# Moving the expert-rank comparison one slot earlier in the second FFN's preparation

## The chip, the cores and the metric

The kernel runs on one core of one Trainium2 chip. The metric is device time in microseconds (us) of one execution; lower is better. A core has five engines with an instruction queue each, which the text calls PE (matrix multiply), DVE (vector), ACT (scalar), POOL (issues the indirect, index-driven transfers here) and SP (issues the plain transfers). Each queue runs in program order; queues meet only at semaphores. PEld is PE's loading of weights.

## The reference

The input `x` is 8 batches of 1024 tokens of 128 numbers. Three residual stages follow each other:

```python
x = x + 0.5 * ffn(layernorm(x))      # first FFN
x = x + attention(layernorm(x))
x = x + 0.5 * ffn(layernorm(x))      # second FFN, same weights

# ffn(x): 8 experts of width 176, of which each token uses 2, and one shared expert
scores = softmax(x @ gate_w.T)
_, idx = top_k(scores + gate_b, 2)           # the two experts of a token
rw     = zeros.at[token, idx].add(scores[idx])
h      = silu((x @ w1[e] + b1[e]) * (x @ w3[e] + b3[e]))
y      = sum_e rw[e] * (h @ w2[e] + b2[e])
z      = (silu((x @ sw1 + sb1) * (x @ sw3 + sb3))) @ sw2 + sb2
return y + z

# attention(x), n = 1024 tokens of a batch
v, gate = split(silu(xn @ W_hidden + b_hidden))      # 256 wide each
q, k    = two affine copies of silu(xn @ W_qk + b_qk)
out     = (relu(q @ k.T / n) ** 2 @ v) * gate @ W_out + b_out
```

All arithmetic is 32 bit. The products that need it are done as three products of a high and a low part ("split" operands, a name with `_h` and one with `_l`).

## The kernel before, in words

Everything is laid out by a schedule that is computed before the instructions are written (`schedule()`, line 118). It is a list of slots; a slot holds named stages, and `run()` (line 186) walks the slots once for each engine and writes what that engine has to do in each stage. So the order of the stages in the list is the order of the instructions in each queue, and a stage moved from one slot to another moves only within the queues that have work in it.

**Preparation of an FFN** (`prep`, one for each batch; i = 0 to 7 for the first FFN, i = 8 to 15 for the second). The tables `PREP[0]` and `PREP[1]` (line 90) give the slot of each step for the two FFNs. The steps: layer norm statistics (`stats0`, `stats1`), normalization and transposes (`turn`, `split`), gate products (`logits`), softmax, `order` (scores plus bias, then all differences between two experts' scores, 128 x 512, line 1065), `rank` (each difference compared with a margin, line 1070, then summed to the rank of each expert, line 1074), `select` and `prefix` (who goes where), `place` (the target rows `idx`, line 1111, after which POOL scatters the tokens, line 1364). Beside it stands the shared expert: `third_a` (PE) and `third` (ACT copies it to `sa`, line 772), `first_a` (PE, lines 509 to 511), `times_a` (DVE multiplies the two, line 1129), `rest` (PE, the last 48 columns), `third_b` (ACT, line 784, to `sbf`), `act_a` (ACT, line 788), `times_b` (DVE, line 1133), `act_b`, `down`, `residual`.

The code of the two DVE steps that change places, shortened:

```python
elif name == "rank":
    dve.wait_ge(route.sem, route.n)
    v.tensor_tensor(diff, diff, least, ALU.is_ge).then_inc(*route.up())
    dve.wait_ge(route.sem, route.n)
    v.tensor_reduce(rk, diff, AX.X, ALU.add).then_inc(*route.up())
elif name == "times_a":
    dve.wait_ge(third.free, third.freed)
    dve.wait_ge(u.full, u.filled)          # first_a's product from PE
    v.tensor_tensor(sa[:], u.t[:], sa[:], ALU.mult).then_inc(u.free, 1)
```

**Attention** is 8 batches of 16 slots. A score block (b, m) is a PE product into the PSUM buffer `rp0`; ACT turns it into relu and squares (lines 898, 900, 901), and DVE makes the low part `a_l` (stage `part`, line 952); PE then does two `value` stages for it, which wait for `a_l`. The products of other stages, `rest`, `first_a`, `qk` and so on, use the PSUM buffer `rp1`, one after the other: each waits until DVE or ACT has emptied the buffer of the one before. `qk` of the next batch (line 693) follows `rest`, so it waits for `times_b`. `times_g0` (line 1324) multiplies the first half of the attention output by the gate and frees the accumulators.

**Where they meet.** The preparation i = 8 + b starts 20 slots after attention batch b, so it lies inside the attention of batches b + 1 and b + 2. The steps in question of preparations 8 to 13 fall within attention, those of 14 and 15 within the second FFN's expert stage. In attention, slot 5 of a batch's 16 holds, for DVE, in this order: `times_a`, `rank`, `part` (b, 3), `split0` of the next batch. The order on DVE within a slot is set by `vector_order()` (line 216), which puts `times_a` first and `part` and the splits last; expert stages (`exp`) come ahead of all.

**Second FFN's experts** (`exp`, f = 1) work on tiles of 256 tokens: load by SP (line 1475), transpose, ACT copies (lines 808, 817), DVE low part `es_l` (line 1215) and product `u` (line 1230), activation, second product, DVE scaling (line 1247), and POOL scatters each result in two transfers (line 1388). After the last scatter the results are loaded, added and stored (lines 1505, 1275, 1277, 1509).

Of the kernel before, what the change touches and what calls it, by code (L numbers as in the profile page):

```python
# [67 lines left out]
def make_groups():  # L68
    out, k = [], 0
    for f in range(2):  # L70
        tile = 0
        for batches in GROUPS[f]:
# [19 lines left out]
         third=11, shift=11, first_a=11, silu=12, times_a=12, rest=12, third_b=13, act_a=13, softmax=13, times_b=13,  # L92
         act_b=14, order=14, rank=15, down=15, select=16, residual=16, prefix=17, place=18,
         weights=19),
    dict(stats0=0, stats1=2, rstd=4, root=5, norm0=7, turn0=8, norm1=8, split0=9, turn1=10, split1=11, logits=12, shift=13,
         silu=14, third_a=15, softmax=15, order=16, third=16, first_a=16, times_a=17, rank=17, rest=18, select=18, prefix=18,
         weights=18, act_a=19, third_b=19, times_b=19, place=20, act_b=21, down=23, residual=24, second=25),
]
TABLE = [1, 6]
# [1482 lines left out]
```

## Time and profile before

| | |
|---|---|
| median of 3 runs | 1133.99 us (1132.8 to 1135.37) |
| profiled execution, its own time | 1135.6 us |
| span of the profiled execution | 1133.8 us |
| PE busy | 969.5 us (86%) |
| DVE busy | 798.7 us (70%) |
| ACT busy | 642.5 us (57%) |
| POOL busy | 547.0 us (48%) |

The span runs from the first to the last instruction of the profile; the time of the execution has 1.8 us more around it. The shares of busy time are means over stages that have different limits, so they tell little of a change in one of them.

### The profile page before, as it was taken

What the parts mean: (1) busy time and instruction counts of PE and PEld (TensorE: products, weight loads), DVE (VectorE), ACT (ScalarE), POOL (GpSimd) and SP (SyncE); (2) the same over time, 40 slices, a digit from 0 to 9 for tenths busy, and PEclk for the clock granted to TensorE, in tenths of its full rate; (3) what the DMA queues carried; (4) which work ended last, traced back from release to release, by engine and by line L of the source; (5) the groups of instructions that cost most, each with busy time, mean ns of one, the idle gap of its engine ahead of it and who ended that gap; (6) DMA issues with size and microseconds to landing.
All of it is one profiled execution on the core that took longest, in us unless ns stands there. A gap on an engine that the chain in (4) does not pass through costs nothing.

```text
span 1133.8 us, 20999 instructions
## 1 busy us (share of the span) xinstructions
PE 969.5 (86%) x6008; PEld 864.9 (76%) x6008; DVE 798.7 (70%) x2461; ACT 642.5 (57%) x1219; POOL 547.0 (48%) x552
## 2 busy tenths in 40 slices
PE   2676579989999899999999999999998988799940
PEld 2556468989998777777878787878787888699940
DVE  5777868774578577798878787876666765455853
ACT  3222135555776678675758586867454555477720
POOL 1077754442177527770605050505042677777772
PEclk9787789999999999999999999999999999899985
DMA  9311222334355211110101010101212233433765
GB/s 373 115 47 49 80 87 82 99 111 146 118 165 158 89 35 45 47 47 1 37 3 37 3 34 5 34 6 34 62 36 62 78 91 93 123 110 108 237 196 186
DMA packets 65150, 98.24 MB, mean 87 GB/s; under 512 B 14000, under 2 KB 48432, under 8 KB 64368
## 3 DMA queue, kind: packets, MB, share of 16 engines
q1 hardware_dynamic: 47760, 61.34, 17.4%
q0 software_dynamic: 17280, 35.56, 9.7%
q8 instruction: 54, 0.88, 0.3%
q14 instruction: 56, 0.46, 0.1%
HBM read 51.36 MB, written 49.48 MB: 89 GB/s over the span
## 4 chain that ended last, share of the span: by engine, by line
PE 66%; DVE 15%; issue 7%; ACT 4%; POOL 3%; DMA 2%; SPq 2%; POOLq 0%; DVEq 0%; ACTq 0%
PE rp L509 5%; PE rp L511 5%; PE rp L510 5%; PE accs L509 4%; PE accs L511 4%; PE accs L510 4%; PE rp L623 4%; PE rp L625 3%; PE rp L624 3%; PE rp L567 3%; POOL ys L1388 3%; PE rp L568 3%; PE rp L613 3%; PE m L719 3%; PE accs L641 2%
## 5 line engine op out<-in xcount | busy, mean ns | idle before, releaser
L1364 POOL DMA_INDIRECT xs<-xn,idx x256 | 259.8, 1015 | 390.2 <-DVE idx L1111 289.3
L1409 POOL DMA_INDIRECT yg<-ys,row x128 | 132.9, 1038 | 112.2 <-DMA ys<-yo 67.5
L1388 POOL DMA_INDIRECT ys<-v_lf,ids x156 | 150.9, 967 | 64.9 <-issue 44.8
L1215 DVE TENSOR_TENSOR es_l<-rp,es_h 128x256 fp32r<-128x256 f32 x156 | 65.8, 422 | 122.3 <-ACT u L817 118.5
L898 ACT ACTIVATE ua<-rp 128x1024 f32<-128x1024 f32 x64 | 65.5, 1024 | 122.0 <-PE rp L511 120.8
L623 PE MATMUL rp<-wb,es_h 128*128 x312 | 115.7, 371 | 8.3 <-issue 6.9
L509 PE MATMUL accs<-a_h,v_h 128*128 128x512 f32 x256 | 106.1, 414 | 11.5 <-DVE a_l L952 7.7
L808 ACT ACTIVATE es_h<-rp 128x256 fp32r<-128x256 f32 x156 | 59.6, 383 | 97.8 <-PE rp L625 95.7
L511 PE MATMUL accs<-a_l,v_h 128*128 128x512 f32 x256 | 102.8, 402 | 0.0
L510 PE MATMUL accs<-a_h,v_l 128*128 128x512 f32 x256 | 102.4, 400 | 0.0
L625 PE MATMUL rp<-wb,es_h 128*128 x312 | 101.9, 327 | 0.0
L624 PE MATMUL rp<-wb,es_l 128*128 x312 | 101.2, 324 | 0.0
L952 DVE TENSOR_TENSOR a_l<-ua,a_h 128x1024 fp32r<-128x1024 f32 x64 | 78.1, 1220 | 30.9 <-ACT ua L901 30.3
L1230 DVE TENSOR_TENSOR u<-rp,u 128x352 f32<-128x352 f32 x156 | 81.9, 525 | 9.8 <-ACT u L817 1.9
L567 PE MATMUL rp<-sd,sa 128*128 128x128 f32 x256 | 56.0, 304 | 26.4 <-ACT sbf L792 17.6
L613 PE MATMUL rp<-const,xld 128*128 128x128 f32 x312 | 61.5, 279 | 19.2 <-DMA xld<-xs 9.0
L640 PE MATMUL accs<-wd,ht 128*128 x364 | 71.0, 277 | 2.1 <-ACT ht L825 2.1
L817 ACT ACTIVATE u<-rp 128x352 f32<-128x352 f32 x156 | 71.5, 458 | 1.0 <-PE accs L511 1.0
L623 PEld LDWEIGHTS rp<-wb,es_h 128*128 128x128 f32 x312 | 59.8, 192 | 14.8 <-issue 14.7
L641 PE MATMUL accs<-wd,ht 128*128 x364 | 70.6, 276 | 0.0
L509 PEld LDWEIGHTS accs<-a_h,v_h 128*128 128x128 f32 x256 | 49.0, 192 | 26.5 <-DVE a_l L952 12.2
L900 ACT ACTIVATE a_h<-ua 128x1024 fp32r<-128x1024 f32 x64 | 67.9, 1060 | 2.0
(211 smaller groups left out, 2798.1 us busy)
## 6 DMA issues: line engine op xcount, KB each, us to landing
xld<-xs SPq DMA_DIRECT2D x78, 130.0 KB
xld<-xs SPq DMA_DIRECT2D x78, 128.0 KB
ys<-yo SPq DMA_DIRECT2D x78, 128.0 KB
yz<-ys SPq DMA_DIRECT2D x32, 256.0 KB, 4.3
X<-x SPq DMA_DIRECT2D x8, 512.0 KB, 16.7
xs<-xn,idx POOLq DMA_INDIRECT x256
out<-X SPq DMA_DIRECT2D x16, 256.0 KB
ys<-v_lf,ids POOLq DMA_INDIRECT x156, 2.4
```

The lines of the kernel that those rows point to most:

```text
L509: mm(o, ah, bh, start=start, stop=False)
L510: mm(o, al, bh, start=False, stop=False)
L511: return mm(o, ah, bl, start=False, stop=stop)
L567: mm(tile(u.t, t), tile(sa, t), tile(sd, 0), start=True, stop=False)
L613: last = nc.tensor.transpose(u.t[:, at:at + P], xld[n % 4][:, k * width:k * width + P], ident)
L623: mm(o, xh, wb[:, bass.ds(w, UP)], start=True, stop=False)
L624: mm(o, xl, wb[:, bass.ds(w, UP)], start=False, stop=False)
L625: last = mm(o, xh, wb[:, bass.ds(w + W_UL, UP)], start=False, stop=True)
L641: last = mm(tile(u.t, k), tile(ht[n % 2], 2), wd[:, bass.ds(w + W_B + k * D, D)], start=False, stop=True)
L1364: gp.indirect_dma_start(out=xs[g.k], out_offset=at, in_=xn_tile(i, t, g.width), in_offset=None)\
L1388: gp.indirect_dma_start(out=ys[TILES[f][m][0].k], out_offset=at, in_=tile(leaving(m), k), in_offset=None)\
L1409: gp.indirect_dma_start(out=yg[:, at % 4, q, j, :], out_offset=None, in_=ys[g.k], in_offset=place)\
```

## The change

In `PREP[1]` the step `rank` goes from slot 17 to slot 16, and in the table's order it stands in front of `times_a`. The first FFN's table `PREP[0]` is not touched. On DVE, the only engine with work in `rank`, its two instructions then follow `order`, ahead of `stats0` of the next preparation (4 instructions of statistics) and of `times_a` with its wait for `first_a`. No instruction is added or removed, in any of the eight preparations.

```diff
@@ PREP[1] @@
-         silu=14, third_a=15, softmax=15, order=16, third=16, first_a=16, times_a=17, rank=17, rest=18, select=18, prefix=18,
+         silu=14, third_a=15, softmax=15, order=16, third=16, first_a=16, rank=16, times_a=17, rest=18, select=18, prefix=18,
```

## Rows read from the trace of the kernel before

**Rows 1.** Chain that ended last, share of the span by engine.

```profile
PE 66%; DVE 15%; issue 7%; ACT 4%; POOL 3%; DMA 2%; SPq 2%; POOLq 0%; DVEq 0%; ACTq 0%
```

**Rows 2.** Busy by stretch, two attention periods (PE, PEld, DVE, ACT, POOL, PEclk, DMA, GB/s).

```profile
527.60:584.70 57.10, 54.13 (x294) 45.28 (x293) 45.57 (x137) 40.34 (x46) 17.23 (x16) 1.00 0.06 20
584.70:641.80 57.10, 56.04 (x304) 47.27 (x303) 45.58 (x131) 40.65 (x47) 17.41 (x16) 1.00 0.06 19
```

**Rows 3.** Timeline around preparation 9's rank: start, duration, what [idle before].

```profile
584.75 1.23 DVE L1129 TENSOR_TENSOR sa<-rp,sa 128x1024 f32<-128x1024 f32 x1 [4.18 <-PE rp L511]
585.89 0.68 DVE L1070 TENSOR_TENSOR diff<-diff,const 128x512 f32<-128x512 f32 x1
...
587.03 0.39 PE L511 MATMUL rp<-q_l,k_h 128*128 128x512 f32 x1
...
587.21 1.22 DVE L952 TENSOR_TENSOR a_l<-ua,a_h 128x1024 fp32r<-128x1024 f32 x1
...
588.48 0.50 PE L509 MATMUL accs<-a_h,v_h 128*128 128x512 f32 x1 [1.06 <-DVE a_l L952]
```

**Rows 4.** Timeline behind it, on ACT, DVE and PE.

```profile
589.48 1.04 ACT L901 ACTIVATE ua<-ua 128x1024 f32<-128x1024 f32 x1
...
590.60 0.60 ACT L853 ACTIVATE ax_h<-m 128x512 fp32r<-128x512 f32 x1
...
591.10 1.05 ACT L788 ACTIVATE sa<-sa 128x1024 f32<-128x1024 f32 x1
...
592.17 1.03 ACT L784 ACTIVATE sbf<-rp 48x1024 f32<-48x1024 f32 x1
...
593.61 1.21 DVE L1133 TENSOR_TENSOR sbf<-rp,sbf 48x1024 f32<-48x1024 f32 x1
...
594.68 0.39 PE L511 MATMUL rp<-q_l,k_h 128*128 128x512 f32 x1
...
594.97 0.47 PE L509 MATMUL rp<-ax_h,ws_h 128*128 128x512 f32 x1
```

**Rows 5.** Timeline of preparation 8, the same places.

```profile
525.43 1.23 DVE L1129 TENSOR_TENSOR sa<-rp,sa 128x1024 f32<-128x1024 f32 x1 [3.00 <-PE rp L511]
...
532.88 1.02 ACT L784 ACTIVATE sbf<-rp 48x1024 f32<-48x1024 f32 x1
...
535.48 1.21 DVE L1133 TENSOR_TENSOR sbf<-rp,sbf 48x1024 f32<-48x1024 f32 x1
...
536.83 0.47 PE L509 MATMUL rp<-ax_h,ws_h 128*128 128x512 f32 x1 [1.17 <-DVE sbf L1133]
```

**Rows 6.** Timeline of preparation 13, the same places.

```profile
823.18 1.04 ACT L788 ACTIVATE sa<-sa 128x1024 f32<-128x1024 f32 x1
...
824.32 1.02 ACT L784 ACTIVATE sbf<-rp 48x1024 f32<-48x1024 f32 x1
...
827.93 0.47 PE L509 MATMUL accs<-a_h,v_h 128*128 128x512 f32 x1 [0.65 <-DVE gate L1324]
```

**Rows 7.** Timeline of preparation 14, in the expert stage.

```profile
865.94 0.42 DVE L1215 TENSOR_TENSOR es_l<-rp,es_h 128x256 fp32r<-128x256 f32 x1 [1.65 <-ACT u L817]
...
870.27 0.46 ACT L817 ACTIVATE u<-rp 128x352 f32<-128x352 f32 x1
...
871.27 0.42 DVE L1215 TENSOR_TENSOR es_l<-rp,es_h 128x256 fp32r<-128x256 f32 x1
...
875.46 0.50 PE L509 MATMUL rp<-xt_h,sbw_h 128*128 128x512 f32 x1 [1.94 <-DVE u L1230]
...
883.76 0.95 POOL L1364 DMA_INDIRECT xs<-xn,idx  x1 [5.53 <-DVE idx L1111]
```

**Rows 8.** POOL's waits, 884 to 1114 us, largest kind (us in total, times, longest).

```profile
POOL ys L1388 <- issue: 43.9, 144, 0.3
```

**Rows 9.** Busy time by stretch: the same PE work in preparations 14 and 15 (columns as in Rows 2).

```profile
875.46:880.01 4.55, 4.55 (x17) 4.06 (x18) 1.25 (x2) 1.09 (x2) 1.91 (x2) 0.62 0.25 76
934.25:937.25 3.00, 3.00 (x17) 2.72 (x18) 0.52 (x2) 1.87 (x2) 2.38 (x3) 1.00 0.43 110
```

## The prediction

> **What bounds the kernel now.** I read the chain that ended last first: PE holds 66% of it, DVE 15%, POOL 3% [rows 1]. Two regimes are mixed in this. Next, busy time by stretch: in attention PE is the pacer. In the period from 584.70 us PE is busy 56.04 of 57.10 us, at full clock, while DVE is busy 45.58 and ACT 40.65 [rows 2]; the periods of preparations 10 and 11 have the same figures to 0.1 us. The missing 1.06 us is one wait, and the timeline names it: at 588.48 PE waits for `a_l` of DVE [rows 3]. In the expert stage POOL becomes the pacer. Its waits from 884 us on are the 0.3 us between two of its own instructions, whichever line they are put down to [rows 8], with one exception: at 883.76 it has waited 5.53 us for `idx` of preparation 14 [rows 7]. From there to its last scatter it never waits for data. So a gain before 883.8 us reaches the end in full, if it reaches `idx` of preparation 14, and a gain after it is worth nothing. Preparation 15, whose rank comes later, drops out of the sum, in either direction.
>
> **The change, part by part.** Nothing is added or removed. On DVE two instructions pass four statistics instructions and `times_a`; they issue no DMA, and PE, ACT, POOL and SP have no work in the stage, so no other queue changes. From the start of the comparison to the start of `a_l` the pair takes 587.21 − 585.89 = 1.32 us of DVE [rows 3].
>
> *Its new place.* DVE is idle for 4.18 us ahead of `times_a` in preparation 9 and 3.00 us in preparation 8 [rows 3, 5], waiting for PE's `first_a`, which needs nothing from the pair; the pair goes in there at no cost. Its cost without that cover would be the same 1.32 us, ahead of `times_a`. The comparison now stands directly behind the difference that it reads, which before it never did; I take the own wait as nothing, with 0.4 us as the upper bound (well over half of its 0.68 us). VectorE: DVE Perf Modes of the Trainium skill says, under "The DRAIN you can't avoid", that a vector instruction is followed by a flush of about its duration less 266 ns, whatever the semaphores do. By that the pair would take some 0.4 us more here, and the sum below would be 0.1 us smaller, in preparation 14 alone; in this trace the comparison takes 0.68 us and comparison and sum together 1.32 us up to the next start [rows 3], and the sum too reads what the instruction before it wrote, so I find no such addition.
>
> *Its old place, preparation 9.* `a_l` follows `times_a` directly and starts at 585.89 instead of 587.21. It ends at 587.11. PE's last product before it began at 587.03 [rows 3]; the next product on another buffer starts 0.29 us after the last one's start (594.97 behind 594.68 [rows 4]), so PE is ready at 587.32, and 588.48 − 587.32 = 1.2 us are gone. What is late next? `qk`, on PE at 594.97, needs the buffer that `times_b` empties, and `times_b` ends at 593.61 + 1.21 = 594.82 [rows 4]: it was just in time. `times_b` needs ACT's `third_b`, and ACT's work there hangs on the score block that PE finished before its wait, so it does not move with the rest. ACT's instruction at 589.48 stays; it ends at 590.52. The one at 591.10 shows that ACT starts an instruction 0.10 us before the end of the one before (590.60 + 0.60), so its successor could start at 590.42 and starts at 590.60. That hole is what can be won: 0.18 us. `act_a` and `third_b` follow back to back, so `third_b` ends at 592.17 − 0.18 + 1.03 = 593.02. `times_b` starts at 593.06 instead of 593.61: 0.55 us earlier, not 1.2 us, and `qk` with it. The rest of the saved wait comes back as a PE wait of some 0.7 us ahead of `qk`. Behind `qk` PE, DVE and ACT all follow with 0.55 us or more. Preparations 9 to 12 have this pattern: 4 × 0.55 = 2.2 us. Bounds for one of them: 0.07 us (as in preparation 13, below) and 1.2 us (the whole wait).
>
> *Preparation 8.* Here DVE also has the last combining steps of the first FFN, and it works without a hole from `a_l` to `times_b` at 535.48, while ACT's `third_b` is done at 532.88 + 1.02 = 533.90 [rows 5]. PE waits 1.17 us for `times_b` [rows 5]. All of it moves by the full 1.32 us, since 534.16 is still behind 533.90. Value 1.32 us; bounds 0.5 and 1.32.
>
> *Preparation 13.* No next batch to split, so ACT is closer: `act_a` at 823.18 follows ACT's square without a hole, `third_b` starts at 824.32 [rows 6]. From 591.10 to 592.17 the same two are 1.07 us apart [rows 4], so `third_b` can start at 824.25. `times_b` follows it, and `times_g0`, for which PE waits at 827.93 [rows 6]. Gain 0.07 us.
>
> *Preparation 14.* In its new place the pair stands ahead of a tile's `es_l` at 865.94, which has 1.65 us of idle before it [rows 7]: 1.32 us fit, with 0.3 us to spare. In its old place it held up `es_l` at 871.27; ACT's copy for it ended at 870.27 + 0.46 = 870.73 [rows 7], so it can start at 870.78, 0.49 us earlier. DVE then works without a hole to the `u` for which PE waits at 875.46, and from there the chain runs to `idx` and to POOL at 883.76 [rows 7]. Gain 0.49 us; bounds 0 and 0.49.
>
> *Sum.* 1.32 + 2.2 + 0.07 + 0.49 = 4.1 us. The profiled execution took 1135.6 us (span 1133.8 and 1.8 around it) and would take 1131.5. It lies 1.6 us above the median of the runs, so against the median the forecast is 1133.99 − 4.1 = 1129.9 us. The bounds of the parts give gains of 0.85 to 6.7 us.
>
> **Rivals.** A difference within 0.2% (2.3 us) is about what a measurement of this kernel cannot tell from no change.
>
> *The whole wait is won.* If ACT's `third_b` were not in the way, preparations 9 to 12 would give 1.2 us each: 1.32 + 4.8 + 0.07 + 0.49 = 6.7 us, 1127.3 us. For it: PE is busy in all the rest of the period [rows 2]. Against it: the ACT instructions from 589.48 to 593.20 with no hole above 0.2 us [rows 4].
>
> *Third block first.* The hole of 0.18 us on ACT is not there (the transposes that it waits for don't move), and preparations 9 to 12 give 0.07 us each as 13 does: 1.32 + 0.28 + 0.07 + 0.49 = 2.2 us, 1131.8 us. Against it: the transposes follow the `value` stage that loses its wait.
>
> *Nothing arrives.* Something in the 70 us between the last attention period that I followed and 883.8 us, or POOL before it, absorbs the gain: 1134.0 us. For it: POOL is the pacer at the end [rows 8]. Against it: POOL waits 5.53 us for DVE there [rows 7].
>
> *Slower: the clock.* After PE's wait of 1.94 us at 875.46 its granted clock fell, mean 0.62 in the stretch, that is to 1.2 GHz for most of it, and the work that takes 3.00 us at full clock took 4.55 [rows 7, 9]: 1.55 us for one fall. The change moves a wait of PE to the place ahead of `qk`, some eight microseconds further on. If the clock fell there in five preparations, 7.75 − 4.1 = 3.6 us are lost: 1137.6 us; three falls are where the gain is gone. Against it: preparation 8's period has PE's waits at both places and shows a clock of 1.00 [rows 2, 5]. TensorE: Matmul & The Clock Gate of the Trainium skill, under "The HAM clock gate", has it that the low clock is the default and that activity releases it; by that rule more waiting in one place can cost the clock, and this trace agrees for 875.46.
>
> *The same fall goes away.* The wait of 1.94 us shrinks to 1.45 and PE's clock stays up there, as it did in preparation 15 [rows 9]: 4.1 + 1.55 = 5.6 us, 1128.4 us.
>
> **How the numbers follow.** Chances: the forecast 0.56, the whole wait 0.10, third block first 0.12, nothing arrives 0.12, slower by the clock 0.05, a fall less 0.05. Predicted: 1129.9 us. The range of 8 in 10 reaches from the whole wait, 1127.3 us, to third block first, 1131.8 us with the 0.5 us by which medians of such runs scatter: 1127.2 to 1132.3 us. Outside lie nothing arrives and the slower case, 0.17 together. Faster by over 0.2%, that is below 1131.7 us: the forecast with nearly all of its 0.56, the whole wait, a fall less, and nearly half of third block first: 0.74. Within 0.2%: nothing arrives and the rest: 0.21. Slower: 0.05.
>
> **What would show it.** In the profile after: in preparations 8 to 13 PE's wait for `a_l` of 1.06 us gone, and the idle of DVE ahead of `times_a` shorter by 1.3 us. In 9 to 12 a new wait of PE of 0.7 us for `sbf` of line 1133, and periods of about 56.5 us in place of 57.1. In 8 the wait of 1.17 us for `sbf` unchanged. `es_l` in front of preparation 14's `times_a` still waiting for ACT. POOL's long wait for `idx` ending some 4.1 us earlier and no wait for data after it. I am wrong if periods shorten by 1.2 us (ACT not in the way), if they don't shorten, or if POOL still starts at 883.8 us.

## The result, and the profile after

| | before | after |
|---|---|---|
| median of 22 runs | 1136.32 us (1132.8 to 1141.21) | 1131.97 us (1129.88 to 1136.46) |
| span of the profiled execution | 1133.8 us | 1130.3 us |

Ratio after to before: 0.9966, 95% interval 0.9954 to 0.9979, that is 3.9 us less (2.4 to 5.2). A second series of the same kernel gave 0.9975 (0.9957 to 0.9993). The change makes the kernel faster, by about a third of a per cent.

The move as the DVE timeline of the profile after has it, preparation 9 (start us, duration us, what, idle before). It answers to [rows 3]:

```profile
577.52 0.69 DVE L1065 TENSOR_TENSOR diff<-bi 128x512 f32<-128x512 f32 x1
578.25 0.69 DVE L1070 TENSOR_TENSOR diff<-diff,const 128x512 f32<-128x512 f32 x1
578.98 0.69 DVE L1074 TENSOR_REDUCE rank<-diff 128x64 f32<-128x512 f32 x1
579.58 0.86 DVE L919 BATCH_NORM_STATS2 st<-X 128x6 f32<-128x128 f32 x4
583.16 1.23 DVE L1129 TENSOR_TENSOR sa<-rp,sa 128x1024 f32<-128x1024 f32 x1 [2.71 <-PE rp L511]
584.30 1.21 DVE L952 TENSOR_TENSOR a_l<-ua,a_h 128x1024 fp32r<-128x1024 f32 x1
```

The pair takes 579.58 − 578.25 = 1.33 us; the idle ahead of `times_a` has shrunk from 4.18 to 2.71 us, by that and by about 0.12 us that the comparison waits for its own input: it starts 0.73 us after the difference, where in the profile before the statistics, which read nothing of it, started 0.61 us after it. `a_l` stands directly behind `times_a`. On PE the wait for `a_l` is gone. What the same stretch shows further on, in the timeline of ACT, DVE and PE after, to be laid beside [rows 4]:

```profile
587.90 1.05 ACT L901 ACTIVATE ua<-ua 128x1024 f32<-128x1024 f32 x1
...
588.85 0.57 ACT L853 ACTIVATE ax_h<-m 128x512 fp32r<-128x512 f32 x1
...
589.32 1.05 ACT L788 ACTIVATE sa<-sa 128x1024 f32<-128x1024 f32 x1
...
590.39 1.02 ACT L784 ACTIVATE sbf<-rp 48x1024 f32<-48x1024 f32 x1
...
591.45 1.22 DVE L1133 TENSOR_TENSOR sbf<-rp,sbf 48x1024 f32<-48x1024 f32 x1 [0.65 <-ACT sbf L784]
...
592.81 0.47 PE L509 MATMUL rp<-ax_h,ws_h 128*128 128x512 f32 x1 [0.65 <-DVE sbf L1133]
```

Four ACT instructions follow each other with none of the long idle marks; DVE now waits for the last of them, and PE for DVE. More than half of what `a_l` gave is back as a wait ahead of `qk`. The period, in the table by stretch (columns as in [rows 2]), is 56.5 in place of 57.1 us:

```profile
583.20:639.70 56.50, 55.85 (x305) 47.20 (x304) 45.74 (x131) 40.49 (x47) 17.42 (x16) 1.00 0.06 20
```

Preparations 13 and 14 on PE, in the profile after (answering to the last row of [rows 6] and the fourth of [rows 7]), and POOL's last wait for data:

```profile
824.11 0.47 PE L509 MATMUL accs<-a_h,v_h 128*128 128x512 f32 x1 [1.89 <-DVE gate L1324]
...
825.54 0.63 PE L510 MATMUL accs<-a_h,v_l 128*128 128x512 f32 x1
825.97 0.63 PE L511 MATMUL accs<-a_l,v_h 128*128 128x512 f32 x1
...
872.66 0.50 PE L509 MATMUL rp<-xt_h,sbw_h 128*128 128x512 f32 x1 [1.47 <-DVE u L1230]
873.00 0.39 PE L510 MATMUL rp<-xt_h,sbw_l 128*128 128x512 f32 x1
...
879.40 0.96 POOL L1364 DMA_INDIRECT xs<-xn,idx  x1 [3.98 <-DVE idx L1111]
```

The granted clock behind the wait in preparation 13, in the table by stretch, is 0.50:

```profile
825.50:827.40 1.90, 1.90 (x6) 1.47 (x5) 1.60 (x8) 0.76 (x1) 1.59 (x2) 0.50 0.12 39
```

So products 0.43 us apart and 0.63 us long are products at 1.2 GHz; at 2.4 GHz they are 0.23 or 0.24 us apart and 0.39 or 0.40 us long (the second profile of this kernel, further below, shows them at the same place). A fall of PE's clock that was behind the wait of 1.94 us in preparation 14 [rows 7, 9] is gone, and a new one is there, in preparation 13. POOL's wait ends at 879.40 in place of 883.76 us; its last scatter starts at 1109.57 instead of 1113.83 us:

```profile
1109.57 0.96 POOL L1388 DMA_INDIRECT ys<-v_lf,ids  x1 [0.30 <-issue]
```

The best measure of each step is the distance between equal instructions of the two profiles, as it leaves out where a profile's clock starts. From one `times_a` to the next (line 1129, start to start, us):

| preparations | before | after | difference | predicted |
|---|---|---|---|---|
| 8 to 9 | 59.32 | 57.98 | −1.34 | −1.32 |
| 9 to 10 | 57.10 | 56.56 | −0.54 | −0.55 |
| 10 to 11 | 57.12 | 56.58 | −0.54 | −0.55 |
| 11 to 12 | 57.11 | 56.56 | −0.55 | −0.55 |
| 12 to 13 | 61.42 | 60.88 | −0.54 | −0.55 |
| 13 to 14 | 51.31 | 52.70 | +1.39 | −0.07 |

Both profiles have a fall of PE's clock between 12 and 13, so it cancels in that row. Other profiles have none there, or a longer one (last experiment).

### The profile page after: what moved, and what is told of

The parts are those of the page before. It is cut to its first block, busy times and chain, and to the rows that moved or that the text cites. A ratio compares the mean times of both kernels' runs of the same rounds, so it can differ in the third digit from the quotient of the medians.

```text
span 1130.3 us, 20999 instructions
## 1 busy us (share of the span) xinstructions
PE 970.1 (86%) x6008; PEld 866.2 (77%) x6008; DVE 800.2 (71%) x2461; ACT 642.0 (57%) x1219; POOL 545.6 (48%) x552
## 4 chain that ended last, share of the span: by engine, by line
PE 67%; DVE 13%; issue 7%; ACT 6%; POOL 2%; DMA 2%; SPq 2%; POOLq 0%; DVEq 0%; ACTq 0%
PE rp L509 5%; PE rp L510 4%; PE rp L511 4%; PE accs L509 4%; PE rp L623 4%; PE accs L511 4%; PE accs L510 4%; PE rp L625 4%; PE rp L624 4%; PE rp L567 3%; PE rp L568 3%; PE rp L613 3%; PE accs L641 3%; PE accs L640 3%; PE m L719 3%
## 5 line engine op out<-in xcount | busy, mean ns | idle before, releaser
L825 ACT ACTIVATE ht<-accs 128x384 f32<-128x384 f32 x91 | 44.7, 491 | 42.5 <-PE m L641 27.6
```

## The experiments

Each kernel was compared with the kernel before, run on the same chip. Milestones come from one profile each.

**The change in parts.** A set of preparations takes the new table and the others the old:

```diff
-        steps = PREP[i // B]
+        steps = EARLIER if i in MOVED else PREP[i // B]
```

`MOVED` is (8,), (9, 10, 11, 12) and (15,); `EARLIER` is the changed table.

> The rank is moved in preparation 8 alone. My theory (the freed 1.32 us of DVE reaches the first FFN's tail of combining steps in full, because DVE works without a hole up to times_b there): preparation 9's times_a, and with it everything up to POOL's wait for preparation 14's idx, 1.3 us earlier; time 1.3 us less (0.11%). Rival, that ACT's third block limits preparation 8 too: 0.5 us or less.

Measured: 8 to 9 takes 57.97 us (−1.35), all periods after it 57.1 as before. Ratio 0.9991 (0.9977 to 1.0004), which agrees with 1.3 us but does not tell it from nothing. PE still waits 1.17 us ahead of `qk` in preparation 8: everything moved together, as DVE is the limit there.

> The rank is moved in preparations 9 to 12 alone. My theory: each attention period with it 0.55 us shorter (56.6 in place of 57.1 us), together 2.2 us at times_a of preparation 13, and a PE wait of 0.6 to 0.7 us ahead of qk in each; time 2.2 us less (0.19%). Rival, the whole wait is won: 1.2 us each, 4.8 us. Rival, third block first: 0.07 us each, 0.3 us.

Measured: 8 to 9 takes 59.30 us; the periods are 56.53, 56.58 and 56.55 us and 12 to 13 takes 60.85; together 2.24 us less. Ratio 0.9978 (0.9959 to 0.9997). The wait ahead of `qk`, in this kernel's PE timeline, where lines lie 4 lower:

```profile
594.60 0.47 PE L513 MATMUL rp<-ax_h,ws_h 128*128 128x512 f32 x1 [0.66 <-DVE sbf L1137]
```

Both rivals for these four, 1.2 us and 0.07 us each, are out.

> The rank is moved in preparation 15 alone, which lies behind the point from which POOL works without waiting for data. My theory: the expert tile behind times_a starts 0.5 us earlier on DVE, POOL's last scatter and the end stay where they were; 0.0 us. Rival, that the engines other than POOL still set the end there: 0.5 us less.

Measured: from the start of `idx` of preparation 14 to POOL's last scatter 230.67 us, 230.63 us before. Ratio 0.9984 (0.9965 to 1.0003). The move in 15 is worth nothing, as POOL does not wait there.

**The wait alone.** The pair goes behind `a_l` and the split, so that only `a_l`'s delay is removed:

```diff
-LATE = ("times_b", "split_v0", "split_v1")
+LATE = ("times_b", "split_v0", "split_v1", "rank")
+    if name == "rank" and stage[1] < B:
+        return 2
```

> The rank keeps its slot in the second FFN but stands behind the attention's low part a_l and the split, not in front of them, so a_l is freed of it without any use being made of DVE's idle time ahead of times_a. My theory (what is won is DVE time between times_a and times_b, and the wait that is left ahead of qk takes back what a_l wins): PE's wait of 1.06 us for a_l is gone, a wait of about 1.2 us for times_b stands ahead of qk in preparations 9 to 12, in preparation 8 that wait grows from 1.2 to 2.4 us, and the time does not change (0 us, at most 0.3). Rival, that the gain is a_l's earlier start alone: as large as the change's own, 3.5 to 4.5 us.

Measured: distances 59.30, 57.11, 57.13 and 57.14 us, none shorter. The wait for `a_l` is gone and this one stands in its place in preparation 9 (PE timeline of this kernel):

```profile
597.34 0.47 PE L511 MATMUL rp<-ax_h,ws_h 128*128 128x512 f32 x1 [1.13 <-DVE sbf L1135]
```

Ratio 0.9986 (0.9967 to 1.0005); one of the ten executions took 3332 us, and nothing recorded shows why. In preparation 8 I had the place wrong: the wait ahead of `qk` stays at 1.1 us, and the rest of what `a_l` gave, 0.9 us, is a new wait for `sel`, which needs the rank. Freeing the instruction for which PE was seen to wait is worth nothing here by itself; the gain comes from the idle time ahead of `times_a`, into which 1.33 us of DVE work went.

**What limits behind the change.** ACT's two instructions of the shared expert change places in slot 19, once on top of the change and once alone:

```diff
-         weights=18, act_a=19, third_b=19, times_b=19, place=20, ...
+         weights=18, third_b=19, act_a=19, times_b=19, place=20, ...
```

> On top of the change, ACT does the third block's copy before the activation of the first part (both in the same slot), so the copy starts about 1.06 us earlier. My theory (behind the change ACT's queue, these two instructions in it, sets when times_b and with it qk can start): the wait of 0.65 us ahead of qk in preparations 9 to 12 goes, their periods shrink from 56.57 to about 55.9 us, preparation 13 wins 0.85 us, preparation 8 nothing (DVE limits it); 3.4 us less than the change, 7.3 us less than before (ratio 0.9936). Rival, that DVE itself, with its work from a_l to times_b, limits the periods: no more than 0.2 us each, ratio 0.996.

> The same exchange on ACT, but the rank left where it was before. My theory (before the change times_b started when DVE was free, not when ACT was done): periods of preparations 9 to 12 stay at 57.1 us, preparation 13 wins 0.2 us; 0.2 us in all. Rival, that ACT's order alone was the limit: as much as with the rank moved, 0.65 us a period and more.

Measured on top of the change: periods of 55.83, 55.84 and 55.81 us, 13 to 14 50.32 us, ratio 0.992 (0.990 to 0.994), median 1127.45 us against 1135.0. In its period PE has no wait left (table by stretch):

```profile
583.90:639.70 55.80, 55.80 (x305) 47.26 (x304) 45.71 (x131) 40.53 (x47) 17.41 (x16) 1.00 0.06 20
```

and in its timeline `times_b` starts straight behind DVE's own work, 0.25 us after the copy:

```profile
590.20 1.02 ACT L784 ACTIVATE sbf<-rp 48x1024 f32<-48x1024 f32 x1
...
590.87 0.68 DVE L952 TENSOR_TENSOR ax_l<-m,ax_h 128x512 fp32r<-128x512 f32 x1
...
591.47 1.21 DVE L1133 TENSOR_TENSOR sbf<-rp,sbf 48x1024 f32<-48x1024 f32 x1
```

Measured for the exchange alone: periods 57.11, 57.09 and 57.12 us, 13 to 14 51.21 us, as without it (the 0.2 us expected there did not come), ratio 1.0011 (0.9997 to 1.0024). In preparation 14 the exchange costs 0.4 us: from `times_a` to `idx` it takes 13.28 us in place of 12.84, and on top of the change 12.83 in place of 12.41. So before the change DVE set `times_b` and ACT's order was free; behind it ACT's order sets it. Each move frees what the other needs: 0.55 us a period with the rank alone, nothing with the exchange alone, 1.28 us with both.

**Is the cover real?** On top of the change the summing is repeated:

```diff
                     dve.wait_ge(route.sem, route.n)
-                    v.tensor_reduce(rk, ...).then_inc(*route.up())
+                    for _ in range(3 if i >= B else 1):
+                        dve.wait_ge(route.sem, route.n)
+                        v.tensor_reduce(rk, ...).then_inc(*route.up())
```

> On top of the change, the summing of the ranks is done three times in place of once in each preparation of the second FFN: 1.4 us more of DVE work in the place to which the rank was moved. My theory (idle DVE time covers it, 2.9 us of it left in preparation 9, 1.7 in 8): periods of preparations 9 to 12 stay at 56.57 us to 0.05 us; only in preparation 14, where 0.3 us of cover are left, PE and idx are 1.1 us late. Rival, that DVE time costs wherever it stands: 1.4 us for each preparation, 9 us in all.

Measured: distances 57.99, 56.52, 56.58 and 56.54 us, as with the change. In preparation 9 the idle ahead of `times_a` shrinks from 2.71 to 1.22 us (DVE timeline of this kernel):

```profile
582.32 2.13 DVE L1076 TENSOR_REDUCE rank<-diff 128x64 f32<-128x512 f32 x3
584.36 0.86 DVE L919 BATCH_NORM_STATS2 st<-X 128x6 f32<-128x128 f32 x4
586.44 1.23 DVE L1131 TENSOR_TENSOR sa<-rp,sa 128x1024 f32<-128x1024 f32 x1 [1.22 <-PE rp L511]
```

From 13 to 14 it takes 54.03 us, 1.33 us more than the change's first profile; both have a fall of the clock in that stretch. There the cover ends, 0.2 us from where I had it. The kernel was run once, 1137.54 us, which says nothing of so small a size.

**The falls of PE's clock in preparation 13.** The changed kernel three more times, and the change in all preparations but 13 twice (`MOVED = (8, 9, 10, 11, 12, 14, 15)`):

> The changed kernel once more, for a second profile and more time runs. My theory: milestones of preparations 8 to 13 as in the first profile to 0.1 us, while the places at which PE's clock falls differ around preparations 13 to 15, since nothing in the program sets them; each fall moves what follows by about 1.6 us. If the fall behind preparation 13 belongs to the change, it is there again and none at preparation 14. Ratio 0.9965, between 0.995 and 0.998.

> The rank is moved in every preparation of the second FFN but 13. My theory (in 13 the move wins 0.07 us and joins PE's two waits of 1.06 and 0.65 us into one of 1.9 us ahead of the second half's first value stage, behind which PE's clock has fallen in three of four profiles that have it and in none of the five that have the two): PE's waits in 13 are the two again, and its clock stays up behind them; preparations 8 to 12 as with the whole change; time at most 0.1 us more than the change where the clock falls in neither, 1.5 us less where it falls in the changed one; ratio about 0.996. Rival (the falls are scatter of each run): a fall behind 13 as often as with the change.

> The same kernel as the one before, a second profile. My theory: again two waits of 1.06 and 0.65 us in preparation 13 and no fall of PE's clock behind them. Rival: a fall in about every second profile.

> The changed kernel, a third profile. My theory: one wait of 1.9 us in preparation 13; a fall of PE's clock behind it is likelier than not (it was there in one of this kernel's two profiles, and in both of two other kernels with the same wait). If it is there, what follows is 1.6 us late. Rival: no more falls there than in the kernels with two short waits.

> The changed kernel, a fourth profile. As for the third: my theory says that a fall of PE's clock behind preparation 13's wait of 1.9 us is likelier than not, the rival that it is rare.

Measured: the distances from 8 to 12 are the same in all five to 0.1 us. The second profile has no fall in 13, where the fall was to be again if it belonged to the change. Without the move in 13, PE has its two waits again (PE timeline of the first's second profile, lines 4 lower):

```profile
817.24 0.50 PE L513 MATMUL accs<-a_h,v_h 128*128 128x512 f32 x1 [1.05 <-DVE a_l L956]
...
823.95 0.47 PE L513 MATMUL accs<-a_h,v_h 128*128 128x512 f32 x1 [0.64 <-DVE gate L1328]
824.26 0.39 PE L514 MATMUL accs<-a_h,v_l 128*128 128x512 f32 x1
```

With the move they are one, and the same program has the fall behind it or not. The third profile of the changed kernel, then the second:

```profile
825.80 0.50 PE L509 MATMUL accs<-a_h,v_h 128*128 128x512 f32 x1 [1.90 <-DVE gate L1324]
826.10 0.62 PE L510 MATMUL accs<-a_h,v_l 128*128 128x512 f32 x1
826.52 0.63 PE L511 MATMUL accs<-a_l,v_h 128*128 128x512 f32 x1
```

```profile
824.38 0.47 PE L509 MATMUL accs<-a_h,v_h 128*128 128x512 f32 x1 [1.90 <-DVE gate L1324]
824.68 0.40 PE L510 MATMUL accs<-a_h,v_l 128*128 128x512 f32 x1
824.92 0.40 PE L511 MATMUL accs<-a_l,v_h 128*128 128x512 f32 x1
```

All profiles together, by PE's waits in preparation 13:

| waits in 13 | profiles | with a fall behind | 13 to 14 without / with it |
|---|---|---|---|
| 1.06 and 0.65 us | before, only 8, only 9 to 12, only 15, exchange alone, all but 13 (2) | 0 of 7 | 51.2 / none |
| one of 1.9 us | change (4), pair behind, filler | 4 of 6 | 51.15 / 52.7 |
| one of 1.03 us | exchange on top of the change | 0 of 1 | 50.32 / none |

The second profile of the change has no fall there but one 47 us behind `times_a` of preparation 13, and takes 51.85; the pair behind `a_l` takes 52.76 with it, the filler is the 54.03 of above. So with the two short waits joined into one the fall was there in four profiles of six, and it costs 52.7 − 51.15 = 1.55 us. Four of six against none of seven would come by chance about once in 50 times. But the idea was formed on the first nine of these (three of four against none of five); the four profiles taken to test it gave one of two against none of two, and the fourth profile, which I expected to have the fall, didn't. That the joined wait brings the fall is the best reading, and not shown. Ratios do not tell it: 0.9963 (0.9947 to 0.998) without the move in 13, against the two series of the change above.

The same thing happens ahead of preparation 13, in a place that the change does not touch. About 41 us behind `times_a` of preparation 12, PE waits 1.64 to 1.68 us for `xt_l` in all 14 profiles, and 16 short products follow; here in the profile after, with a stretch behind it:

```profile
794.20 0.25 PE L545 MATMUL m<-gw,xt_h 128*128 128x16 f32 x1 [1.66 <-DVE xt_l L1035]
```

```profile
798.70:800.70 2.00, 2.00 (x7) 1.61 (x7) 1.23 (x2) 0.00 (x0) 0.00 (x0) 0.50 0.26 75
```

In 11 of the 14 the clock falls behind it, in four of these for twice as long. The distance from 12 to 13 tells it (us; the exchange on top of the change, with a fall and 60.09 us, is left out):

| rank of preparation 12 | no fall | a fall | a fall twice as long |
|---|---|---|---|
| in its old place | 59.79 (exchange alone) | 61.36 to 61.42 (before, only 8, pair behind) | 63.05 (only 15) |
| moved | 59.28, 59.30 (change 2nd, all but 13 2nd) | 60.81 to 60.88 (change 1st and 3rd, only 9 to 12) | 62.42 to 62.48 (change 4th, filler, all but 13) |

Within each column the move gives 0.5 to 0.6 us. A fall ahead of 13 does not by itself set off one in 13: five of the seven profiles with two waits have one ahead and none in 13. Nor is the length of a wait enough: behind the wait of 1.94 us in preparation 14 the clock fell in one of six profiles, behind the 1.66 us here in 11 of 14. Something beside the length of the wait matters; no run here takes it apart.

## Why the prediction was right, and where it was wrong

*PE paces attention, POOL the end.* Right. A gain ahead of POOL's wait for `idx` reached the last scatter: 4.36 us at the wait, 4.26 us at the last scatter. The move in 15 gave nothing. The last stretch, from the last scatter to the end, took 20.7 us in the profile after and 20.0 before; in the other profiles it takes 19.7 to 20.7 us, and I take it for scatter.

*The pair's new place costs nothing.* Right, shown twice: by the distances and by 1.4 us more of work in the same place. The comparison starts 0.73 us after the start of the difference, whose duration is 0.69 us, in the first fence above; the own wait, taken as nothing, is 0.12 us against an instruction that does not read the difference, and DVE's idle time covers it. VectorE: DVE Perf Modes of the Trainium skill, "The DRAIN you can't avoid", gives a flush that is estimated from its figure at 0.4 us for such an instruction. On top of the duration there are only 0.04 us here.

*Preparations 9 to 12, 0.55 us each.* Right, 0.54 us measured, with the wait of 0.65 us ahead of `qk` that was forecast, and for the reason given: ACT's order, since exchanging two ACT instructions takes that wait away.

*Preparation 8.* Right, 1.34 us.

*Preparation 14, 0.49 us.* From `times_a` to `idx` it took 12.40 us after, against 12.83 us with the move in 8 alone: 0.43 us, near enough. Against the profile before the difference is 14.39 − 12.40 = 1.99 us, since there the fall of the clock was in it; I had priced that fall at 1.55 us and gave its going a chance of 0.05. No profile of a kernel with the move in 14 has it, but of the six without the move only that one has, so its going cannot be credited to the change.

*Preparation 13, 0.07 us: the step that failed.* The queue argument in it holds: from `times_a` to `times_b` it took 7.81 instead of 7.87 us. But the term stopped at the queue and put the joining of two waits at nothing. The wait of 1.06 us did not vanish, it was pushed onto the wait of 0.65 us, and behind the one wait of 1.9 us PE was at 1.2 GHz in four of six profiles. In the first pair of profiles the step measured +1.39 us in place of −0.07; on the mean of those six it is an estimated −0.07 + 0.67 × 1.55 = +1.0 us. That the joining is the cause stays open, as said above. I had the mechanism as a rival, but at the wrong place, ahead of `qk` in preparations 9 to 12, where none of the profiles of the change shows a fall: PE's wait there is 0.65 us. I also took the fall in preparation 14 for the only one near; the trace before has one between 12 and 13 too, where PE waits 1.65 us. TensorE: Matmul & The Clock Gate of the Trainium skill, "The HAM clock gate", has the low clock as the default, which activity releases. The trace of 13 agrees; the 1.94 us of preparation 14, with a fall in one profile of six, shows that a wait need not bring it.

*The sum and the time.* Leaving out the falls, the steps add up to 1.34 + 2.17 + 0.06 + 0.43 = 4.0 us against 4.1 us. In the first pair of profiles the new fall in 13 and the one gone in 14 cancel; that this pair still shows 4.36 us at POOL's wait, so near the forecast, is luck. With the falls in 13 on the mean, the estimate is about 3.0 us. Both lie within the two intervals measured, 2.4 to 5.2 and 0.8 to 4.9 us. The time itself, 1131.97 us, lies 2.1 us above the 1129.9 us forecast and barely inside the range. That is no step of the mechanism but the level that I subtracted from: 1133.99 us was the median of three runs, and the 22 runs of the same kernel gave 1136.32 us. I gave 0.5 us for the scatter of medians; it was 2.3 us for three runs.

## What to carry to other kernels

Where an engine waits for a late instruction, look for idle time earlier in the queue that holds it up and for work that can go there; then follow the release to the next wait, as another queue's order may give back half of it, and moving that too may be worth more than the first move (here 9 us for both against 4). When a wait is pushed onto another one, look in several profiles at what the clock does behind long waits of the same stretch, and put a fall at the joined wait into the range: here it cost 1.55 us in four of six profiles, and the length of a wait alone did not foretell it. A forecast of a few tenths of a per cent is better made as a difference, since the level of three runs was off by more than half of it.

## What the runs showed of the hardware

The program's milestones repeat from run to run to 0.1 us over 50 us of work, while the falls of PE's clock come and go in the same program: in four profiles of the changed kernel the one ahead of preparation 13 is there twice, once more at double length and once not at all, the one in preparation 13 twice, and one 47 us behind it once. A fall cost 1.55 to 1.6 us in most places, 3.2 us at double length, and 0.7 us in the last of these. That is of the size of most effects of this study, so a single profile's span cannot rank such kernels, and distances between equal instructions can.
